# attention3: the sum of the softmax weights over both key halves, taken by TensorE instead of GpSimd

## The chip, the cores and the metric

The kernel runs on one NeuronCore of a Trainium2 chip. A core has five engines that run their own instruction streams and meet at semaphores: TensorE (PE, matrix products), VectorE (DVE), ScalarE (ACT), GpSimd (POOL) and SyncE (SP, which here only issues DMAs). TensorE writes to PSUM (eight banks), the others read PSUM or SBUF. The metric is the device time of one execution in microseconds; less is better.

## The reference, cut to what matters

The program is a stack of four layers of cross-attention and feed-forward on x of shape (16, 64, 256), each added to x after a layer norm. The change touches only the last attention, with 8 heads of width 8 in a channel-first layout:

```python
def _L3_xattn_ref(q, k, v, gamma):
    qh = q.reshape(B, h, dq, Lq)          # B 16, h 8, dq 8, Lq 256
    kh = k.reshape(B, h, dq, Lk)
    vh = v.reshape(B, h, dv, Lk)
    qk = jnp.einsum('bhdq,bhdl->bhql', qh, kh) * scale
    sm = jax.nn.softmax(qk, axis=-1)
    ret = jnp.einsum('bhql,bhdl->bhdq', sm, vh)
    return gamma * ret.reshape(B, Dv, Lq)

x = x + _L3_xattn_ref(_layernorm(x), ctx_2048, ctx_2048, L3_xattn_gamma)
```

So each query position needs, over 256 keys, the exponentials of its scores, their products with the values, and their plain sum, by which the result is divided.

## The kernel before, in words

`attention3` is one stage between the feed-forward `ffn2` and the last stage `ffn3`; all engines meet at its start and its end. It works on 64 units (`NP`). A unit is two groups of heads (`e_` 0 and 1), and each has 256 keys, held as two key halves of 128 partitions (`KD` = 2), against 256 queries. Eight units (`UT`) make a tile j of 128 rows of x; there are eight tiles.

For every unit there are two products on TensorE. First `top_scores` (a helper, L1762) makes queries x keys, so that VectorE can take the maxima over the keys (`top`, L1774). When a tile has its eight, they are transposed (`turn_tops`, L1768, copied by `turned`, L1779) and go by DMA to DRAM and back as one more row of the queries (`tops_of`). Then `exp_scores` (L2168) makes keys x queries with the maximum already subtracted, and ScalarE takes the exponential of a 128x1024 tile (L2222) into `e`, a ring of `NE` = 6 units.

The list `products` fixes the order on TensorE: exponent scores of unit i and maxima scores of unit i + 14 (`AHEAD`) alternate, with one turn for each tile. All these share `NB` = 3 double banks, so the n-th product waits in `free_banks` until its consumer has read product n - 3. When the maxima have run out, about three quarters of the way, only exponent scores are left.

Between the products TensorE runs `values(pair, step)` (L2187) for pairs of units: steps 0 and 1 multiply the two key halves of `e` with the values (`values_of`), and step 2 multiplies with ones (`ones_of`) what GpSimd has added up: L2136 adds the two key halves of a whole unit, 128x512 fp32, into the buffer `both`. Each step is four matmuls of 32 columns of weights (one for each quadrant of the output rows) and 256 columns of data in fp32, which appear in the trace as eight instructions each. After an odd i >= 3 comes step 0, after the following product step 1, after the next even i step 2. Step 2 ends the pair with `s_o`, which frees the pair's slots in `e`, and, after four pairs, releases VectorE's division: `invert` (L2234, reciprocal of the sums in PSUM), then `result` (L2241, product in PSUM times the reciprocal; L2243, the addition to x, both inputs in SBUF).

GpSimd also lays the values for the tile after next (`lay_values`, L2113, eight small copies) after unit 5 of a tile, and splits the normalized x of the late tiles into bf16 parts (`split_late`, L2125 and L2128).

Of the kernel before, what the change touches and what calls it, by code (L numbers as in the profile page):

```python
# [19 lines left out]
ALU = mybir.AluOpType  # L20
# [4 lines left out]
B, S, D = 16, 64, 256  # L25
# [5 lines left out]
KD = D // P  # L31
# [2020 lines left out]
def attention3(nc, sems, m, bank, given):  # L2052
# [6 lines left out]
    NB = 3  # L2059
    NE = 6  # L2060
    AHEAD = 2 * UT - 2
    SPLIT_LATE = (2, 6, 10, 14)
    NORM_LATE = 3

# [9 lines left out]
    with ExitStack() as ctx:  # L2074
# [7 lines left out]
        values_of = sb("a3_values", [P, 2, KD, 4, 4 * QUAD])  # L2082
        ones_of = sb("a3_ones", [P, 4 * QUAD])
        e = sb("a3_e", [P, NE, 2, KD, D])
        both = m.spare[:, 0:NE * 2 * D].rearrange("p (i e n) -> p i e n", i=NE, e=2)
        inv = sb("a3_inv", [P, D])
        root = sb("a3_sqrt_warm", [P, 1])
        y = sb("a3_y", [P, D])
# [1 line left out]
        s_rest = sems("a3_parts_rest")  # L2090
        s_sT = sems("a3_exp_scores")
        s_exp = sems("a3_exp")
        s_both = sems("a3_e_both")
        s_o = sems("a3_out")
        s_inv = sems("a3_inv")
        s_y = sems("a3_y")
# [3 lines left out]
        with nc.Block() as block:  # L2100
            @block.gpsimd
            def _(pool):
                nc.gpsimd.memset(values_of[:, :, :, :, :], 0.0).then_inc(s_values, 1)  # L2103
                nc.gpsimd.memset(ones_of[:, :], 0.0).then_inc(s_values, 1)
                pool.wait_ge(s_values, 2)
                for l in range(4):
                    nc.gpsimd.memset(ones_of[:, l * WIDE:l * WIDE + N3], 1.0).then_inc(s_values, 1)
                def lay_values(j):
                    if j >= 2:
                        pool.wait_ge(s_o, (j - 1) * UT // 2)  # L2110
                    for k in range(KD):
                        for l in range(4):
                            ins = nc.gpsimd.tensor_copy(  # L2113
                                values_of[:, j % 2, k, :, l * WIDE:l * WIDE + N3],
                                m.ctxT[:, k, j * P:(j + 1) * P].rearrange("p (q l d) -> p q l d", l=4, d=N3)[:, :, l, :])
                    ins.then_inc(s_values, 1)

                def split_late(j):
                    own = j - HT
                    xn = norms[1].xn[:, own, :]  # L2120
                    pool.wait_ge(norms[1].s_xn, own + 1)
                    for n, c in enumerate(at):
                        if n:
                            pool.wait_ge(s_rest, 2 * own + n)
                        nc.gpsimd.tensor_copy(late_parts[:, own, c, :], xn).then_inc(s_parts_late, 1)  # L2125
                        if n < 2:
                            pool.wait_ge(s_parts_late, 3 * own + n + 1)
                            nc.gpsimd.tensor_tensor(xn, xn, late_parts[:, own, c, :], ALU.subtract).then_inc(s_rest, 1)  # L2128

                lay_values(0)  # L2130
                lay_values(1)
                for i in range(NP):
                    pool.wait_ge(s_exp, i + 1)
                    if i >= NE:
                        pool.wait_ge(s_o, (i - NE) // 2 + 1)
                    nc.gpsimd.tensor_tensor(both[:, i % NE, :, :], e[:, i % NE, :, 0, :], e[:, i % NE, :, 1, :], ALU.add).then_inc(s_both, 1)  # L2136
                    if i in SPLIT_LATE:
                        split_late(HT + SPLIT_LATE.index(i))
                    if i % UT == 5 and i > UT and i // UT + 1 < NT:
                        lay_values(i // UT + 1)  # L2140
# [12 lines left out]
            def _(pe):  # L2153
# [18 lines left out]
                def values(pair, step):  # L2172

                    j, l = pair // 4, pair % 4
                    if step == 0:
                        pe.wait_ge(s_exp, 2 * pair + 2)
                        if l == 0:
                            pe.wait_ge(s_values, 6 + j + 1)
                            if j >= 2:
                                pe.wait_ge(s_y, j - 1)  # L2180
                    if step == 2:
                        pe.wait_ge(s_both, 2 * pair + 2)
                    for quad in range(4):
                        s_, e_ = quad // 2, quad % 2
                        at = (2 * pair + s_) % NE
                        left, right, of = (ones_of, both[:, at, e_, :], 1) if step == 2 else (values_of[:, j % 2, step, quad, :], e[:, at, e_, step, :], 0)
                        mm = nc.tensor.matmul(bank[6 + j % 2][quad * QUAD:(quad + 1) * QUAD, of * D:(of + 1) * D],  # L2187
                                              left[:, l * QUAD:(l + 1) * QUAD], right,
                                              start=(l == 0 and step == 0), stop=(l == 3 and step > 0),
                                              skip_group_check=True)  # L2190
                    if step == 2:
                        mm.then_inc(s_o, 1)

                for n, (kind, i) in enumerate(products):
# [6 lines left out]
                    elif kind == "turn":  # L2201
                        free_banks(n)
                        given.turn_tops(pe, i, bank[2 * (n % NB)])
                    else:
                        exp_scores(n, i)
                        if i >= 3:
                            values((i - 3) // 2, 0 if i % 2 else 2)
                            if i + AHEAD >= NP and i % 2:
                                values((i - 3) // 2, 1)
                values(NP // 2 - 2, 2)  # L2210
                for step in range(3):
                    values(NP // 2 - 1, step)

            @block.scalar
# [453 lines left out]
```

## Time and profile before

| | before |
|---|---|
| median of 3 runs | 943.39 us (942.07 to 943.89) |
| the profiled execution | 942.82 us, span 941.0 us |
| granted TensorE clock, mean | 0.813 |
| busy over the span: PE, DVE, ACT, POOL | 737.7, 741.0, 524.5, 287.0 us |
| exponentials L2222, 64 times | 65.0 us |
| GpSimd's additions L2136, 64 times | 80.6 us |
| reductions to maxima L1774, 64 times | 76.5 us |

The span runs from the first to the last instruction of the core. Busy shares are averages over all stages; what the change is worth is decided inside `attention3`, which fills the stretch from 642.7 to 762.2 us of the span. In views of the trace "PE" are matmuls and "PEld" weight loads, which overlap them. A row of a timeline has its start, its length, engine, line, operation, output<-inputs and a count of merged instructions; a bracket at its end says how long the engine stood idle before and what ended that.

### The profile page before, as it was taken

To read this page: it belongs to the slowest core of one execution; us is meant where nothing else is said; L and a number is where in the kernel's file an instruction comes from. 1 tells how busy PE (TensorE), PEld (TensorE's weight loads), DVE (VectorE), ACT (ScalarE), POOL (GpSimd) and SP (SyncE) were. 2 spreads that over 40 slices of the span, in tenths; PEclk is the share of its full clock that TensorE was granted. 3 is DMA by queue.
4 is the path that set the end of the run, shared out by engine and by line. 5 is a ranking of instruction groups with operands and counts; after the bars stand their busy time and mean duration, and the time that the engine had idled before them with its cause. 6 is when DMAs were issued, how large, how long until landed. Compare 5 with 4: busy or idle time off the path is not lost. (4 is left out here: it accounts for less than half of the span.)

```text
span 941.0 us, 15494 instructions
## 1 busy us (share of the span) xinstructions
PE 737.7 (78%) x5679; PEld 488.9 (52%) x5679; DVE 741.0 (79%) x1312; ACT 524.5 (56%) x825; POOL 287.0 (30%) x350
## 2 busy tenths in 40 slices
PE   5976646777786747985659998996798849899997
PEld 4764412333332334763548886772222225788886
DVE  5897669999999976988959767767788684787776
ACT  1495348887787845853446655444745643334332
POOL 2810067766667640001000000005988830000000
PEclk9978955555555557996869999997989979999999
DMA  9368135655665620120000298200211011111101
GB/s 319 119 114 162 48 65 84 110 102 102 101 102 88 103 46 12 34 46 12 0 1 1 52 164 140 51 1 2 69 37 36 3 53 33 52 51 51 35 17 46
DMA packets 150076, 62.68 MB, mean 67 GB/s; under 512 B 118896, under 2 KB 145648, under 8 KB 150000
## 3 DMA queue, kind: packets, MB, share of 16 engines
q1 hardware_dynamic: 148784, 61.39, 31.2%
q8 instruction: 45, 0.74, 0.3%
q10 hardware_dynamic: 1216, 0.30, 0.1%
q14 instruction: 31, 0.25, 0.1%
HBM read 26.67 MB, written 7.41 MB: 36 GB/s over the span
## 5 line engine op out<-in xcount | busy, mean ns | idle before, releaser
L1022 ACT ACTIVATE a_probs_pair<-banks,a_bias,a_qscale 128x1024 uint8<-128x1024 f32 x128 | 154.5, 1209 | 41.1 <-DVE a_bias L1070 35.1
L1066 DVE TENSOR_REDUCE a_top<-banks 128x1 f32<-128x1024 f32 x128 | 155.6, 1216 | 10.8 <-PE banks L921 10.8
L905 POOL CAST a_probsT<-a_probs_pairT 128x1024 bf16<-128x1024 uint8 x128 | 128.7, 1044 | 56.1 <-DMA a_probs_pairT<-a_probs_pair 29.4
L921 PE MATMUL banks<-kT,a_qT 48*128 48x512 bf16 x256 | 77.4, 605 | 56.8 <-ACT a_probs_pair L1022 53.6
L1774 DVE TENSOR_REDUCE a_negtop<-banks 128x4 bf16<-128x1024 f32 x64 | 76.5, 1215 | 21.9 <-PE banks L1762 21.9
L2222 ACT ACTIVATE a_e<-banks 128x1024 f32<-128x1024 f32 x64 | 65.0, 1024 | 43.9 <-PE banks L2168 42.6
L2136 POOL TENSOR_TENSOR w2T<-a_e 128x512 f32<-128x512 f32 x64 | 80.6, 1281 | 14.7 <-ACT a_e L2222 14.4
L921 PEld LDWEIGHTS banks<-kT,a_qT 48*128 48x128 bf16 x256 | 13.3, 101 | 92.8 <-ACT a_probs_pair L1022 83.6
L932 PEld LDWEIGHTS banks<-v,a_probsT 128*128 128x128 bf16 x1024 | 35.4, 105 | 45.2 <-issue 23.0
L2502 DVE SCALAR_TENSOR_TENSOR x<-banks,f_comb,x 128x256 f32<-128x256 f32 x128 | 55.5, 477 | 0.2 <-PE banks L2383 0.2
L2416 ACT ACTIVATE f_silu<-banks 128x512 f32<-128x512 f32 x34 | 20.3, 597 | 61.1 <-PE banks L2352 61.1
L1898 PE MATMUL banks<-f_xT_high,f_w_high 128*128 128x512 f32 x128 | 51.9, 405 | 2.7 <-DVE f_xT_low L1988 2.7
L2352 PE MATMUL banks<-f_xT_high,f_w_high 128*128 128x512 f32 x136 | 53.9, 396 | 0.0
L2352 PE MATMUL banks<-f_xT_low,f_w_high 128*128 128x512 f32 x136 | 53.5, 394 | 0.0
L2352 PE MATMUL banks<-f_xT_high,f_w_low 128*128 128x512 f32 x136 | 53.2, 391 | 0.0
L2103 POOL MEMSET a_values<- 128x2048 f32 x1 | 1.8, 1810 | 163.4 <-POOLq L68 163.4
L1898 PE MATMUL banks<-f_xT_low,f_w_high 128*128 128x512 f32 x128 | 51.6, 403 | 0.0
L1898 PE MATMUL banks<-f_xT_high,f_w_low 128*128 128x512 f32 x128 | 51.2, 400 | 0.0
L2441 DVE TENSOR_TENSOR f_h<-f_silu,banks 128x512 f32<-128x512 f32 x34 | 23.4, 687 | 30.4 <-ACT f_silu L2416 30.4
L932 PE MATMUL banks<-v,a_probsT 128*128 128x16 bf16 x1024 | 44.6, 176 | 2.1 <-POOL a_probsT L905 2.1
L2383 PE MATMUL banks<-f_w_high,f_h_high 128*128 128x256 f32 x136 | 38.9, 286 | 4.9 <-DVE f_h_low L2445 4.9
L1909 PE MATMUL banks<-f_w_high,f_h_high 128*128 128x256 f32 x128 | 37.8, 295 | 6.3 <-DVE f_h_low L2027 6.3
(319 smaller groups left out, 1880.1 us busy)
## 6 DMA issues: line engine op xcount, KB each, us to landing
f_w_raw<-in_L_ffn_experts_gate_up SPq DMA_DIRECT2D x16, 256.0 KB, 2.7
k_parts_dram<-a_kop SPq DMA_DIRECT2D x4, 768.0 KB, 10.4
a_kop<-k_parts_dram SPq DMA_DIRECT2D x2, 1536.0 KB, 19.0
w2T<-in_L_ffn_w_gating SPq DMA_DIRECT2D x2, 1024.0 KB, 11.4
f_w_raw<-in_L_ffn_experts_down SPq DMA_DIRECT2D x16, 128.0 KB, 2.8
q_parts_dram<-a_parts SPq DMA_DIRECT2D x16, 96.0 KB, 2.3
w_packed<-q_parts_dram SPq DMA_DIRECT2D x8, 192.0 KB, 3.4
q_parts_dram<-a_parts_late SPq DMA_DIRECT2D x16, 96.0 KB, 1.9
```

What stands on the lines that cost most here:

```text
L905: nc.gpsimd.tensor_copy(aT[:, k % NV, e_, :, :].rearrange("p c q -> p (c q)"), twoT[:, k % NA, :, :].rearrange("p c q -> p (c q)").bitcast(U8)
L921: mm = nc.tensor.matmul(bank[2 * (u % NS) + c][:, :], qT[rows, j % 2, h, :], m.kT[rows, h, :], start=True, stop=True)
L932: mm = nc.tensor.matmul(bank[6][:, at:at + N1], aT[:, u // 2 % NV, u % 2, c, :], m.v1[:, c, h * N1:(h + 1) * N1], start=(c == 0), stop=(c ...
L1022: nc.scalar.activation(two[:, k % NA, :].bitcast(U8).rearrange("p (n two) -> p n two", two=2)[:, :, u % 2], m.two_banks[u % NS][:, :], ACT ...
L1066: nc.vector.tensor_reduce(top[:, at], m.two_banks[u % NS][:, :], X, ALU.max, negate=True).then_inc(s_top, 1)
L1774: self.nc.vector.tensor_reduce(self.neg[:, self.row_of(i), :], two_banks[:, :].rearrange("p (i n) -> p i n", n=D), X, ALU.max, negate=True ...
L1898: mm = nc.tensor.matmul(bank[2 * gu + n % 2][:, :], left, right, start=(i == 0), stop=(i == len(ops) - 1))
L2136: nc.gpsimd.tensor_tensor(both[:, i % NE, :, :], e[:, i % NE, :, 0, :], e[:, i % NE, :, 1, :], ALU.add).then_inc(s_both, 1)
L2222: nc.scalar.activation(e[:, i % NE, :, :, :].rearrange("p e c n -> p (e c n)"), m.two_banks[place["exp", i]][:, :], ACT.Exp, scale=N3 ** - ...
L2352: mm = nc.tensor.matmul(bank[2 * gu + n % 2][:, :], left, right, start=(i == 0), stop=(i == len(ops) - 1))
L2383: mm = nc.tensor.matmul(bank[4 + 2 * (n % 2) + j // 2][:, (j % 2) * D:(j % 2 + 1) * D], left, right.rearrange("p k f -> p (k f)"), start=( ...
L2502: ins = nc.vector.scalar_tensor_tensor(m.x_all[:, t, :], out, comb[:, t, expert - 1:expert], m.x_all[:, t, :], ALU.mult, ALU.add)
```

## The change

TensorE multiplies both key halves of `e` with the ones itself, in two steps (2 and 3) where there was one, and both add up in the same PSUM region. The sum of a pair is complete at `LAST` = 3. GpSimd's addition, its semaphore `s_both` and the buffer `both` are gone, and with them TensorE's wait on that semaphore ahead of step 2; GpSimd still waits for each exponential, so that its copies and splits keep their places.

```diff
--- before.py
+++ after.py
@@ -2059,6 +2059,7 @@
     NB = 3
     NE = 6
     AHEAD = 2 * UT - 2
+    LAST = 2 * KD - 1
     SPLIT_LATE = (2, 6, 10, 14)
     NORM_LATE = 3
 
@@ -2082,7 +2083,6 @@
         values_of = sb("a3_values", [P, 2, KD, 4, 4 * QUAD])
         ones_of = sb("a3_ones", [P, 4 * QUAD])
         e = sb("a3_e", [P, NE, 2, KD, D])
-        both = m.spare[:, 0:NE * 2 * D].rearrange("p (i e n) -> p i e n", i=NE, e=2)
         inv = sb("a3_inv", [P, D])
         root = sb("a3_sqrt_warm", [P, 1])
         y = sb("a3_y", [P, D])
@@ -2090,7 +2090,6 @@
         s_rest = sems("a3_parts_rest")
         s_sT = sems("a3_exp_scores")
         s_exp = sems("a3_exp")
-        s_both = sems("a3_e_both")
         s_o = sems("a3_out")
         s_inv = sems("a3_inv")
         s_y = sems("a3_y")
@@ -2131,9 +2130,6 @@
                 lay_values(1)
                 for i in range(NP):
                     pool.wait_ge(s_exp, i + 1)
-                    if i >= NE:
-                        pool.wait_ge(s_o, (i - NE) // 2 + 1)
-                    nc.gpsimd.tensor_tensor(both[:, i % NE, :, :], e[:, i % NE, :, 0, :], e[:, i % NE, :, 1, :], ALU.add).then_inc(s_both, 1)
                     if i in SPLIT_LATE:
                         split_late(HT + SPLIT_LATE.index(i))
                     if i % UT == 5 and i > UT and i // UT + 1 < NT:
@@ -2178,17 +2174,16 @@
                             pe.wait_ge(s_values, 6 + j + 1)
                             if j >= 2:
                                 pe.wait_ge(s_y, j - 1)
-                    if step == 2:
-                        pe.wait_ge(s_both, 2 * pair + 2)
                     for quad in range(4):
                         s_, e_ = quad // 2, quad % 2
                         at = (2 * pair + s_) % NE
-                        left, right, of = (ones_of, both[:, at, e_, :], 1) if step == 2 else (values_of[:, j % 2, step, quad, :], e[:, at, e_, step, :], 0)
+                        part, of = step % KD, step // KD
+                        left, right = ones_of if of else values_of[:, j % 2, part, quad, :], e[:, at, e_, part, :]
                         mm = nc.tensor.matmul(bank[6 + j % 2][quad * QUAD:(quad + 1) * QUAD, of * D:(of + 1) * D],
                                               left[:, l * QUAD:(l + 1) * QUAD], right,
-                                              start=(l == 0 and step == 0), stop=(l == 3 and step > 0),
+                                              start=(l == 0 and step == 0), stop=(l == 3 and part > 0),
                                               skip_group_check=True)
-                    if step == 2:
+                    if step == LAST:
                         mm.then_inc(s_o, 1)
 
                 for n, (kind, i) in enumerate(products):
@@ -2205,10 +2200,13 @@
                         exp_scores(n, i)
                         if i >= 3:
                             values((i - 3) // 2, 0 if i % 2 else 2)
-                            if i + AHEAD >= NP and i % 2:
+                            if i % 2 == 0:
+                                values((i - 3) // 2, LAST)
+                            elif i + AHEAD >= NP:
                                 values((i - 3) // 2, 1)
-                values(NP // 2 - 2, 2)
-                for step in range(3):
+                for step in range(2, LAST + 1):
+                    values(NP // 2 - 2, step)
+                for step in range(LAST + 1):
                     values(NP // 2 - 1, step)
 
             @block.scalar
```

In the middle of the stage, TensorE's rows (the maxima of unit i + 14 at L1762, exponent scores at L2168, values and ones at L2187) stood so before:

```order
L2187 MATMUL banks<-a_e,a_values 32x256 x4
L2168 MATMUL banks<-w2T,a_kop 128x256 x4
L2187 MATMUL banks<-w2T,a_ones 32x256 x4
L1762 MATMUL banks<-a_kop,w2T 128x256 x4
L2168 MATMUL banks<-w2T,a_kop 128x256 x4
L2187 MATMUL banks<-a_e,a_values 32x256 x4
```

and stand so now, with line numbers some four lower:

```order
L2182 MATMUL banks<-a_e,a_values 32x256 x4
L2164 MATMUL banks<-w2T,a_kop 128x256 x4
L2182 MATMUL banks<-a_e,a_ones 32x256 x8
L1762 MATMUL banks<-a_kop,w2T 128x256 x4
L2164 MATMUL banks<-w2T,a_kop 128x256 x4
L2182 MATMUL banks<-a_e,a_values 32x256 x4
```

Nothing changes places; the step with ones has twice the matmuls and reads `e` itself.

On GpSimd, from the copies of tile 2's values to the end of the stage, stood before:

```order
L2113 COPY a_values<-ctxT 128x4x8 x8
L2136 TENSOR_TENSOR w2T<-a_e 128x512
L2125 CAST a_parts_late<-w_packed 128x256
L2128 TENSOR_TENSOR w_packed<-w_packed,a_parts_late 128x256
L2125 CAST a_parts_late<-w_packed 128x256
L2128 TENSOR_TENSOR w_packed<-w_packed,a_parts_late 128x256
L2125 CAST a_parts_late<-w_packed 128x256
L2136 TENSOR_TENSOR w2T<-a_e 128x512 x7
L2113 COPY a_values<-ctxT 128x4x8 x8
L2136 TENSOR_TENSOR w2T<-a_e 128x512 x8
```

and now:

```order
L2112 COPY a_values<-ctxT 128x4x8 x8
L2124 CAST a_parts_late<-w_packed 128x256
L2127 TENSOR_TENSOR w_packed<-w_packed,a_parts_late 128x256
L2124 CAST a_parts_late<-w_packed 128x256
L2127 TENSOR_TENSOR w_packed<-w_packed,a_parts_late 128x256
L2124 CAST a_parts_late<-w_packed 128x256
L2112 COPY a_values<-ctxT 128x4x8 x40
```

The additions (`w2T` is the memory in which `both` lies) are gone from between the splits and the copies. The last row merges the copies of five tiles, which still wait each for its exponential.

## Rows read from the trace of the kernel before

**Rows 1.** Stage in stretches: width, each engine's busy us (x), PEclk, DMA share, GB/s

```profile
656.98:666.61 9.63, 8.94 (x125) 3.15 (x122) 7.07 (x6) 7.88 (x13) 9.23 (x11) 0.98 0.34 84
666.61:683.39 16.78, 12.06 (x166) 4.11 (x162) 12.35 (x12) 9.90 (x14) 16.20 (x27) 1.00 0.22 49
683.39:698.38 14.99, 14.75 (x165) 4.49 (x162) 13.06 (x12) 7.62 (x8) 13.04 (x18) 0.77 0.24 55
698.38:712.97 14.59, 11.93 (x166) 4.12 (x163) 12.77 (x12) 8.21 (x9) 11.47 (x17) 1.00 0.25 58
712.97:727.56 14.59, 11.92 (x166) 4.12 (x163) 12.78 (x12) 8.20 (x9) 11.48 (x17) 1.00 0.01 2
727.56:742.14 14.58, 11.92 (x165) 4.11 (x162) 12.77 (x12) 8.20 (x9) 11.47 (x17) 1.00 0.01 2
742.14:749.14 7.00, 5.89 (x90) 2.28 (x87) 3.27 (x4) 5.36 (x6) 6.59 (x14) 1.00 0.02 5
749.14:762.19 13.05, 11.25 (x160) 4.07 (x160) 9.31 (x3) 7.98 (x8) 12.36 (x11) 1.00 0.01 1
684.60:691.40 6.80, 6.66 (x55) 1.69 (x53) 6.16 (x7) 2.52 (x3) 5.70 (x6) 0.50 0.02 5
```

**Rows 2.** Timeline of PE, the cycle that begins at 712.97

```profile
717.43 0.40 PE L1762 MATMUL banks<-a_kop,w2T 48*128 48x256 bf16 x4 [1.45 <-DVE a_negtop L1774]
717.66 0.39 PE L2168 MATMUL banks<-w2T,a_kop 49*128 49x256 bf16 x4
...
720.35 0.40 PE L1762 MATMUL banks<-a_kop,w2T 48*128 48x256 bf16 x4
721.96 0.40 PE L2168 MATMUL banks<-w2T,a_kop 49*128 49x256 bf16 x4 [1.21 <-DVE a_negtop L1774]
```

**Rows 3.** Timeline of DVE, the same cycle

```profile
714.55 1.75 DVE L2234 RECIPROCAL a_inv<-banks 128x256 f32<-128x256 f32 x1
716.22 1.16 DVE L1774 TENSOR_REDUCE a_negtop<-banks 128x4 bf16<-128x1024 f32 x1
...
717.88 1.23 DVE L1774 TENSOR_REDUCE a_negtop<-banks 128x4 bf16<-128x1024 f32 x1 [0.39 <-PE banks L1762]
719.02 0.48 DVE L2241 SCALAR_TENSOR_TENSOR a_y<-banks,gamma,a_inv 128x256 f32<-128x256 f32 x1
719.53 1.23 DVE L2243 TENSOR_TENSOR x<-x,a_y 128x256 f32<-128x256 f32 x1
720.69 2.34 DVE L1774 TENSOR_REDUCE a_negtop<-banks 128x4 bf16<-128x1024 f32 x2
```

**Rows 4.** Timeline of PE, exponent scores alone

```profile
744.73 1.07 PE L2187 MATMUL banks<-a_e,a_values 128*32 128x256 f32 x16
745.73 0.40 PE L2168 MATMUL banks<-w2T,a_kop 49*128 49x256 bf16 x4
746.06 0.64 PE L2187 MATMUL banks<-w2T,a_ones 128*32 128x256 f32 x8
746.63 0.40 PE L2168 MATMUL banks<-w2T,a_kop 49*128 49x256 bf16 x4
```

**Rows 5.** Timeline of PE, the first step with ones

```profile
655.96 1.08 PE L2187 MATMUL banks<-w2T,a_ones 128*32 128x256 f32 x8
```

**Rows 6.** Timeline of PE, the longest wait for GpSimd

```profile
682.82 0.64 PE L2187 MATMUL banks<-w2T,a_ones 128*32 128x256 f32 x8 [2.55 <-POOL w2T L2136]
```

**Rows 7.** Instructions on x: line, operation, count, ns min/median/max, first and last start

```profile
L2243 DVE TENSOR_TENSOR x<-x,a_y x8: 424/1226/7069, 673.2 to 764.6; 128x256 f32<-128x256 f32 x8
...
L111 DVE TENSOR_SCALAR w_packed<-x,a_ln_moments,a_ln_rstd x4: 403/403/854, 648.1 to 649.5; 128x256 f32<-128x256 f32 x4
```

**Rows 8.** Timeline of POOL, the cycle that begins at 712.97

```profile
719.20 1.28 POOL L2136 TENSOR_TENSOR w2T<-a_e 128x512 f32<-128x512 f32 x1 [1.38 <-ACT a_e L2222]
720.42 1.47 POOL L2113 COPY a_values<-ctxT 128x32 f32<-128x32 f32 x8
```

**Rows 9.** Timeline of PE, the wait for the last row of maxima

```profile
749.14 0.40 PE L2168 MATMUL banks<-w2T,a_kop 49*128 49x256 bf16 x4 [1.11 <-DMA w2T<-neg_top_dram]
```

## The prediction

> **What bounds the stage now.** The chain of waits that ended last reaches back only into the last stage, so I read `attention3` by stretches first, then by the timelines of PE and DVE. In [rows 1] a stretch of four pairs of units begins where TensorE starts the maxima scores that stand just ahead of a division. The reader is to see three nearly equal stretches of 14.59 us with PE busy 11.9 and DVE busy 12.8: neither is full, they wait for each other in turn. [Rows 2] show where. A pair in which TensorE waits for nothing takes 720.35 - 717.43 = 2.92 us. The other two waits of the cycle come after VectorE's extra work: 1.45 us at 717.43, after the reciprocal, and 1.21 us at 721.96, after the addition to x. Counted from start to start, the pair with the reciprocal takes 717.43 - 712.97 = 4.46 us, 1.54 above a free pair, and the third, 14.59 - 4.46 - 2 x 2.92 = 4.29 us, 1.37 above it. Both times TensorE may not start a product before VectorE has read the one three places earlier.
>
> Two stretches are longer. The one from 666.61 takes 16.78 us, since TensorE stood 2.55 us for GpSimd's sum [rows 6]: GpSimd was busy for 16.20 of 16.78 us [rows 1]. The one from 683.39 takes 14.99, with the clock granted at one half (1.2 instead of 2.4 GHz) from 684.60 to 691.40 [rows 1], just behind that idle time.
>
> **What is added.** 32 pairs get one more step of four matmuls. Its price stands in [rows 4], clock 1.00: a single step takes 746.63 - 746.06 = 0.57 us until the next product starts, two steps in a row 745.73 - 744.73 = 1.00. The second step beside the first costs 0.43 us. The new step stands directly behind its like, so I take 0.43; the ends are 0.43 and 0.57, the lone step. A free pair becomes 3.35 us. All 32 together are 13.8 us of TensorE work.
>
> The Trainium skill (TensorEngine Tiling (Array Packing), Key Properties) says that changing the tiling mode drains the array, while tiles of one mode run independently. That the second step is 0.14 us cheaper than the first agrees with it, and by that rule the new step brings no further drain; if it did, about 22 unhidden steps would cost 22 x 0.14 = 3.1 us more.
>
> **What is removed.** GpSimd's 64 additions, TensorE's wait for them, and what they hold up on VectorE. [Rows 7]: the addition to x takes 0.42 us where GpSimd rests and 1.23 in the median; one of the four normalizations at the start takes 0.85 instead of 0.40. [Rows 3, 8] show how: at 719.53 VectorE wants to add, GpSimd has been adding since 719.20, and VectorE is through at 720.76, soon after GpSimd's end at 720.48. The eight copies behind it then take 1.47 us [rows 8]. The Trainium skill (SBUF — State Buffer, on who holds the shared port pair) says that the pair is locked for a whole instruction, and a VectorE instruction with two SBUF inputs blocks against a GpSimd one that reads SBUF. The row at 719.53 agrees; the 7.07 us of one addition in [rows 7] are more than one instruction of GpSimd and are taken up among the rivals.
>
> **The cycle after, step by step.**
> The pair with the reciprocal. VectorE's chain sets it: maxima, reciprocal (1.67 from start to start), maxima again (1.16), then the release [rows 3]. None of it reads what GpSimd touched, so it stays 4.46 us. TensorE's own work grows from 2.92 to 3.35 inside it and is hidden by the 1.54 us of wait. Cost 0.
>
> The pair behind it has no wait now: 3.35, that is +0.43, but its extra step pushes only TensorE; VectorE's row of maxima 717.88, product 719.02 and addition 719.53 keep their places. The exponent scores behind it would start 0.23 us after the maxima scores, as at 717.66 [rows 2]; they start 1.61 after, a wait of 1.38. Of that the added step takes 0.43. The addition shrinks. With GpSimd's addition gone, its eight copies start when the exponential is done, where the addition starts now (719.20), so at 719.53 VectorE meets copies. One of them is 1.47 / 8 = 0.18 us, so I take the addition as 0.42 + 0.16 = 0.58 us, 0.65 less than 1.23. The wait left is 1.38 - 0.43 - 0.65 = 0.30 us. Its ends: 0.14 (addition undisturbed, 0.42) and 0.95 (it waits for all eight copies, to 720.45 or so, and is as late as now).
>
> So a cycle is 4.46 + 3 x 3.35 + 0.30 = 14.81 us.
>
> **The sum**, stretch by stretch of [rows 1]:
> - Start. The normalization is 0.45 us quicker [rows 7] and on TensorE's path. The first added step falls into the half clock: there a lone step takes 656.98 - 655.96 = 1.02 us [rows 5 and 1], so the second about 2 x 0.43 = 0.86. Net +0.4 (0 if the clock rises in time).
> - 656.98 to 666.61, three pairs: 3 x 3.35 = 10.05 against 9.63, +0.4. The stretch held a small wait for GpSimd, which is why it is not more.
> - From 666.61: 14.81 against 16.78, -2.0. The wait for GpSimd goes; late next is TensorE itself.
> - From 683.39: 14.81 against 14.99, -0.2. The half clock goes with the idle time before it; it cost only 0.4 there, since VectorE's reciprocal was in the same place.
> - Three cycles to 742.14: 44.43 against 43.76, +0.7.
> - 742.14 to 749.14: 0. TensorE ends it waiting 1.11 us for a DMA [rows 9], which VectorE started after a reciprocal and the copy of the maxima. From that the chain is unchanged, and TensorE with three steps more would be there after 5.9 - 0.2 + 3 x 0.43, some 6.7 to 7.0 us, so just under cover. If the cover fails, up to +0.3.
> - 749.14 to 762.19: exponent scores 0.33 us each (746.06 - 745.73), steps as above. One product and a double step, 1.33; three times two products and two double steps, 3 x 2.66 = 7.98; the last product and eight steps in a row, 0.33 + 0.57 + 7 x 0.43 = 3.91, with 0.07 for the end of the last. In all 13.29 against 13.05, which had waits for GpSimd in it: +0.2.
>
> Sum +0.4 + 0.4 - 2.0 - 0.2 + 0.7 + 0 + 0.2 = -0.5 us. On the profiled execution of 942.82 (span 941.0) that is 942.3; the median of the runs is 0.57 above the profiled one, so on 943.39 it is **942.9 us**. ScalarE keeps its pace (65 us of exponentials in 119), and the ring `e`, freed one step later, has a unit or two to spare. The last stage begins alike.
>
> So 13.8 us of added work cost almost nothing: 5 of 32 steps lie under the reciprocal, 5 more mostly under the addition's wait, 3 under the DMA, and the rest is paid by the waits for GpSimd.
>
> **The rivals.**
> Slower, by starvation: VectorE's addition does not get between GpSimd's copies. For it speaks the 7069 ns in [rows 7], where GpSimd's additions stood back to back; against it that six other additions got in at GpSimd's next boundary (median 1226 ns). The place is the third pair of five cycles; the wait is then 0.95 instead of 0.30, 5 x 0.65 = +3.3, time 946.2. It decides from an addition of about 1.1 us on. The skill's rule of the lock (SBUF — State Buffer) alone would let VectorE in after one instruction, and leave my sum. Chance 0.22.
>
> Slower, by the price of the step: 0.57 instead of 0.43 wherever it is not hidden (3 + 15 + some 4 at the end), 22 x 0.14 = +3.1, time 946.0; or waits that do not absorb at all, 13.8 less some 3.5 of GpSimd's waits, 953. Against both stand [rows 4] and the slack of 1.54. Chance 0.08 together.
>
> Faster, by the clock: TensorE works at the half clock up to 656.98, where a step takes 1.02 instead of 0.57. If a busier TensorE got the full clock one or two pairs sooner it saves up to 2 us; with the undisturbed addition, 5 x 0.16 = 0.8 more, time 940.4. Against it: VectorE's normalizations make the early pauses, and they stay. Chance 0.18.
>
> That the change leaves GpSimd's work in place, or a wait for it, is excluded by its rows in the order: none of the 64 additions is left.
>
> **Chances and range.** Forecast 0.52. Within 0.2% (1.9 us, about what the measurement tells from no change) holds the forecast with a wait left of 0.14 to about 0.7 us in each cycle. Same 0.52, slower 0.22 + 0.08 = 0.30, faster 0.18. The range reaches into both neighbours: 940.8 to 946.4; the likeliest case alone has 941.7 to 944.3.
>
> **What would show it.** PE rows of ones with 16 instructions and 1.07 us; free pairs of 3.35 us; 4.46 us at each reciprocal; L2243 with a median near 0.6 us (over 1.1 is the starvation); no wait for POOL; stretches of 14.8 us, the second no longer different; the clock at 1.00 from about 657 on. Wrong would be a stage (119.5 us from 642.7 to 762.2) that is over 122 or under 117.5 us long, or a new half clock inside it.

## The result, and the profile after

The changed kernel is faster, by 0.3%: 939.31 us in the median of 20 runs (936.22 to 940.80) against 942.30 for 20 runs of the kernel before (939.02 to 944.63); the ratio is 0.997, with a 95% interval of 0.9959 to 0.9981. So it gains some 2.8 us, between 1.8 and 3.9. The prediction said 942.9 on a kernel before of 943.39, with no change as the likeliest case, and its range began at 940.8: the measured time lies below it. (The three runs of before that it started from lay 1.1 us above the median of the twenty. On its own base of 943.39 the ratio would give 940.6, still just below the range.)

The profiled execution took 940.08 us, span 938.3. Its span is 2.7 us shorter than that of before. The same stretches of the attention as in [rows 1], then the way into the last stage:

```profile
658.22:668.25 10.03, 10.03 (x148) 3.86 (x145) 7.07 (x6) 7.58 (x12) 2.53 (x5) 1.00 0.35 80
668.25:682.91 14.66, 13.64 (x197) 5.15 (x193) 12.08 (x12) 9.79 (x15) 6.52 (x18) 1.00 0.26 57
682.91:697.61 14.70, 13.66 (x198) 5.17 (x195) 12.11 (x12) 8.23 (x9) 1.46 (x8) 1.00 0.24 55
697.61:712.30 14.69, 13.65 (x198) 5.15 (x194) 12.11 (x12) 8.18 (x9) 1.46 (x8) 1.00 0.27 58
...
741.68:748.36 6.68, 6.68 (x105) 2.77 (x102) 2.70 (x4) 5.12 (x6) 1.26 (x8) 1.00 0.01 2
748.36:761.65 13.29, 13.29 (x212) 5.84 (x208) 2.67 (x3) 8.32 (x9) 0.00 (x0) 1.00 0.01 2
761.65:765.97 4.32, 0.00 (x0) 0.00 (x0) 2.67 (x4) 0.04 (x1) 0.00 (x0) 0.77 0.00 0
765.97:775.47 9.50, 3.67 (x16) 3.27 (x17) 7.45 (x27) 6.67 (x12) 0.00 (x0) 0.57 0.47 130
775.47:782.50 7.03, 7.03 (x17) 1.52 (x17) 1.05 (x2) 1.87 (x2) 0.00 (x0) 1.00 0.16 54
782.50:938.30 155.80, 145.18 (x824) 127.20 (x824) 117.33 (x238) 55.12 (x87) 0.00 (x0) 0.98 0.13 40
```

The last four of them answer to these of the kernel before, in the same view: from TensorE's last step of the attention to VectorE's first statistics, from there to the router's first matmul, the router's matmuls, and the rest.

```profile
762.19:766.84 4.65, 0.00 (x0) 0.00 (x0) 2.67 (x3) 0.04 (x1) 0.00 (x0) 0.60 0.00 0
766.84:776.35 9.51, 3.68 (x17) 3.28 (x18) 7.46 (x27) 6.67 (x12) 0.00 (x0) 0.50 0.43 130
776.35:785.26 8.91, 8.91 (x17) 1.73 (x17) 1.04 (x2) 1.87 (x2) 0.00 (x0) 0.79 0.13 43
785.26:941.00 155.74, 145.17 (x824) 127.26 (x824) 117.29 (x238) 55.09 (x87) 0.00 (x0) 0.99 0.14 40
```

What the reader is to see: the cycles of four pairs are all alike, 14.66 to 14.70 us, with PE busy 13.65 of them instead of 11.92; no half clock is left inside the attention behind its first 15 us; and the third line from the end, the router, takes 7.03 us at the full clock where it took 8.91 with a mean clock of 0.79. That last one lies in a stage that the change does not touch.

The budget of the 2.7 us, in differences of after to before:

| stretch | predicted | measured |
|---|---|---|
| up to the first maxima scores (642.77 to 643.60) | 0 | +0.8 |
| start, to the first pair behind a step with ones | +0.4 | +0.4 |
| three pairs | +0.4 | +0.4 |
| first cycle | -2.0 | -2.1 |
| second cycle | -0.2 | -0.3 |
| three cycles | +0.7 | +0.3 |
| to the unit that needs the last row of maxima | 0 | -0.3 |
| the end | +0.2 | +0.2 |
| from TensorE's last step to the last stage | 0 | -0.3 |
| last stage | 0 | -1.8 |
| sum | -0.5 | -2.7 |

One cycle after, TensorE first, then VectorE, then GpSimd:

```profile
716.77 0.40 PE L1762 MATMUL banks<-a_kop,w2T 48*128 48x256 bf16 x4 [1.02 <-DVE a_negtop L1774]
717.00 0.39 PE L2164 MATMUL banks<-w2T,a_kop 49*128 49x256 bf16 x4
...
719.11 1.07 PE L2182 MATMUL banks<-a_e,a_ones 128*32 128x256 f32 x16
720.11 0.39 PE L1762 MATMUL banks<-a_kop,w2T 48*128 48x256 bf16 x4
720.52 0.40 PE L2164 MATMUL banks<-w2T,a_kop 49*128 49x256 bf16 x4
```

```profile
715.55 1.16 DVE L1774 TENSOR_REDUCE a_negtop<-banks 128x4 bf16<-128x1024 f32 x1
...
718.35 0.47 DVE L2239 SCALAR_TENSOR_TENSOR a_y<-banks,gamma,a_inv 128x256 f32<-128x256 f32 x1
718.86 0.47 DVE L2241 TENSOR_TENSOR x<-x,a_y 128x256 f32<-128x256 f32 x1
719.25 3.83 DVE L1774 TENSOR_REDUCE a_negtop<-banks 128x4 bf16<-128x1024 f32 x3
```

```profile
718.69 1.46 POOL L2112 COPY a_values<-ctxT 128x32 f32<-128x32 f32 x8 [13.23 <-ACT a_e L2220]
```

The step with ones is one run of 16 instructions, 1.07 us, and the next product starts 1.00 after it began, as read from [rows 4]. The free pair is 720.11 - 716.77 = 3.34. Behind the reciprocal TensorE still waits (1.02). The addition at 718.86 falls among the eight copies that started at 718.69 and takes 0.47 instead of 1.23 [rows 3].

### The profile page after: what moved, and what is told of

Its sections match the earlier page's. It is cut to its first block and busy times, and to the rows that moved or that the text cites. A ratio compares the mean times of both kernels' runs of the same rounds, so it can differ in the third digit from the quotient of the medians.

```text
span 938.3 us, 15915 instructions
## 1 busy us (share of the span) xinstructions
PE 745.0 (79%) x5931; PEld 495.3 (53%) x5935; DVE 730.0 (78%) x1312; ACT 524.7 (56%) x825; POOL 207.1 (22%) x286
## 5 line engine op out<-in xcount | busy, mean ns | idle before, releaser
L2182 PE MATMUL banks<-a_e,a_values 128*32 128x256 f32 x512 | 40.1, 397 | 0.0
L2381 PE MATMUL banks<-f_w_high,f_h_low 128*128 128x256 f32 x136 | 38.9, 286 | 0.0
```

Of the source, the lines that this page charges most:

```text
L2381: mm = nc.tensor.matmul(bank[4 + 2 * (n % 2) + j // 2][:, (j % 2) * D:(j % 2 + 1) * D], left, right.rearrange("p k f -> p (k f)"), start=( ...
```

## The experiments

The stage is measured below from its first maxima scores to the start of its last reciprocal (of its first half, where it is split, for the first figure of that kernel), the way out from there to the first statistics of the last stage, and the last stage from there to the end of the span. Where a kernel was profiled twice both stand.

| kernel | stage | way out | last stage | time to before, 95% interval |
|---|---|---|---|---|
| before (two profiles) | 119.49, 119.45 | 4.59, 4.57 | 174.2, 174.3 | 0.9998 (0.9984 to 1.0012) |
| after (two profiles) | 118.11, 117.90 | 4.25, 4.25 | 172.3, 172.3 | 0.9970, 0.9972 (0.9960 to 0.9985) |
| step_only | 122.45 | 4.57 | 174.5 | 1.0043 (1.0026 to 1.0060) |
| additions_gone | 111.47 | 4.25 | 172.3 | 0.9880 (0.9858 to 0.9902) |
| reciprocal_split | 115.60 | 4.26 | 174.6 | 0.9965 (0.9951 to 0.9979) |
| last_stage_late | 118.10 | 5.91 | 174.2 | 1.0014 (0.9996 to 1.0031) |
| start_busy | 116.65 | 4.26 | 174.1 | 0.9966 (0.9948 to 0.9984) |
| after_busy | 118.31 | 4.33 | 172.3 | 0.9970 (0.9954 to 0.9987) |
| before_busy (two profiles) | 120.83, 119.37 | 4.66, 4.66 | 172.3, 174.2 | 1.0007 (0.9993 to 1.0022) |
| spare_semaphore | 118.12 | 4.27 | 172.3 | one run, 940.97 us |
| best | 114.50 | 4.33 | 172.4 | 0.9943 (0.9923 to 0.9963) |

What comes before the attention varies between executions, whatever the kernel: its first maxima scores began between 639.5 and 645.0 us. So spans are compared from there on: 298.2 us for before, both times, and 294.7 and 294.5 for after, 3.6 us less.

**step_only**: the added step without the removal.

```diff
                     pool.wait_ge(s_exp, i + 1)
+                    if i >= NE:
+                        pool.wait_ge(s_o, (i - NE) // 2 + 1)
+                    nc.gpsimd.tensor_tensor(both[:, i % NE, :, :], e[:, i % NE, :, 0, :], e[:, i % NE, :, 1, :], ALU.add).then_inc(s_both, 1)
...
                         act.wait_ge(s_o, (i - NE) // 2 + 1)
+                        act.wait_ge(s_both, i - NE + 1)
```

> TensorE takes both key halves as in the changed kernel, but GpSimd keeps its 64 additions (their sum is read by nobody; ScalarE waits for them before it overwrites a slot of e). Theory 1 (the change is a trade of 0.43 us of TensorE a pair against what GpSimd's additions hold up): the addition to x again takes about 1.2 us, the wait behind it is about 0.9 instead of 0.2 us, so three of the five cycles take 15.3 to 15.5 us instead of 14.69; the second one again about 16.5 since GpSimd has 16.2 us of work in it; the stage, from the first maxima scores to the last reciprocal, is 122 to 124 us long against 118.1 after and 119.5 before, and the time is 2 to 4 us above the kernel before. Theory 2 (the additions cost nothing but the one long wait, what moved the time lies elsewhere): cycles of 14.7 us, time within 1 us of the changed kernel.

Measured 945.53 us, 1.0043 of before, some 4 us more. The instructions on x:

```profile
L2247 DVE TENSOR_TENSOR x<-x,a_y x7: 661/1232/6246, 675.9 to 760.0; 128x256 f32<-128x256 f32 x7
...
L111 DVE TENSOR_SCALAR w_packed<-x,a_ln_moments,a_ln_rstd x4: 400/402/854, 649.8 to 651.2; 128x256 f32<-128x256 f32 x4
```

and two reciprocals of neighbouring cycles with the addition between them:

```profile
702.11 1.75 DVE L2238 RECIPROCAL a_inv<-banks 128x256 f32<-128x256 f32 x1
...
707.09 1.23 DVE L2247 TENSOR_TENSOR x<-x,a_y 128x256 f32<-128x256 f32 x1
...
717.56 1.75 DVE L2238 RECIPROCAL a_inv<-banks 128x256 f32<-128x256 f32 x1
```

The additions are back at 1232 ns in the median and one of 6.2 us, the late normalization at 854, and a cycle is 717.56 - 702.11 = 15.45 us, in the forecast band of 15.3 to 15.5. Theory 1 holds; the first cycle with a division, where 16.5 was expected, took 15.7. So with TensorE's work the same, GpSimd's additions cost 15.45 - 14.69 = 0.76 us a cycle, which is what VectorE's addition to x has lost, 1.23 - 0.47. The wait that ScalarE got in this kernel ends none of its idle time in the trace.

**additions_gone**: the removal without the added step. The kernel leaves out the sum over the second key half, so it shows a price and is no candidate.

```diff
-    LAST = 2 * KD - 1
+    LAST = KD
...
-                            if i % 2 == 0:
-                                values((i - 3) // 2, LAST)
-                            elif i + AHEAD >= NP:
+                            if i % 2 and i + AHEAD >= NP:
```

> GpSimd's additions are gone and TensorE still makes one step with ones, over the first key half only: the sum over the second key half is left out. Theory 1: a cycle is 4.46 + 2 x 2.92 + 2.92 and a wait of about 0.6 behind the addition to x, 13.9 us against 14.59 before and 14.69 after; no wait for GpSimd; three pairs at the start 8.8 us, the end 10.7 to 11 us. In sum 9 to 11 us less than before, so that the added step, by difference, costs the changed kernel about 7 to 8 of its 13.8 us. Theory 2 (the steps are mostly hidden, the removal is worth little): 3 to 5 us less than before.

Measured 931.11 us, 0.988 of before: 11 us less, at the upper end of the forecast. Its cycle, in the timeline of TensorE:

```profile
712.37 0.40 PE L1762 MATMUL banks<-a_kop,w2T 48*128 48x256 bf16 x4 [1.45 <-DVE a_negtop L1774]
...
716.12 0.40 PE L2164 MATMUL banks<-w2T,a_kop 49*128 49x256 bf16 x4 [0.45 <-DVE a_negtop L1774]
...
726.19 0.40 PE L1762 MATMUL banks<-a_kop,w2T 48*128 48x256 bf16 x4 [1.45 <-DVE a_negtop L1774]
```

726.19 - 712.37 = 13.82 us. The wait behind the reciprocal is 1.45 as in [rows 2], the one behind the addition has fallen from 1.21 to 0.45, and the added step takes 0.43 of the first and fills most of the second (after: 1.02 and 0.18). By difference of the two kernels the added steps cost 118.0 - 111.5 = 6.5 us of the stage, of 13.8 us of work; 7 to 8 were expected. The difference is net of idle time and half clock that only the shorter kernel has: its first two cycles with a division took 14.65 and 14.50 us instead of 13.82 (a half clock in one, 0.59 us of waiting for a row of maxima in the other), and it waited 1.30 us for the last row. The additions cost 122.45 - 118.0 = 4.5 with the steps in place, and 119.5 - 111.5 = 8.0 without them. In this order the trade is 8.0 against 6.5; in the other, 122.45 - 119.5 = 3.0 for the steps against 4.5.

**after_again, before_again**: second profiles.

> The changed kernel once more, for a second profile and more times. Theory 1 (stage): the stage is again 118.1 us long from the first maxima scores to the last reciprocal, whatever the last stage does. Clock theory (the 1.8 us that the last stage was shorter in the profile of after are not a property of the change but of where the granted clock rose in that execution): in some execution the sixteen matmuls of the router take 8 to 9 us again instead of 7.03, at the half clock, and the time varies by about 2 us with it. Rival: the router takes 7.03 us in every profile of a kernel without the additions.

> The kernel before once more, for a second profile. Clock theory: the stage is again 119.5 us from the first maxima scores to the last reciprocal, with the router between 6.96 and 9.1 us according to where the granted clock rises. If the half clock inside the stage, just behind the wait for GpSimd's sum, is there again, it belongs to that wait; if not, it was that execution's.

The stages repeat to 0.2 us and the last stages to 0.1, and so does the half clock inside the attention of before, both times in the stretch from 41.8 us after the first maxima scores, 2 us behind the long wait for GpSimd's sum. That alone does not show that it belongs to that wait. In before_busy (below) TensorE waited as long, and the clock stayed full in the stretch behind it:

```profile
683.79 0.64 PE L2187 MATMUL banks<-w2T,a_ones 128*32 128x256 f32 x8 [2.55 <-POOL w2T L2136]
```

```profile
684.60:691.40 6.80, 5.35 (x77) 1.92 (x75) 6.17 (x7) 3.19 (x4) 6.08 (x6) 1.00 0.02 5
```

And additions_gone, where TensorE never waits for GpSimd, has a half clock in its first cycle with a division:

```profile
670.43:673.83 3.40, 3.40 (x30) 0.75 (x28) 2.60 (x4) 2.52 (x5) 1.46 (x8) 0.52 0.16 35
```

So the wait is neither enough nor needed for a half clock in the attention. The expectation that the router would vary from one execution to the next failed for both: it took 7.0 us twice after and 8.8 to 8.9 twice before. What varies is what comes before the attention.

**last_stage_late**: the router's clock.

```diff
+        pause = sb("f3_pause", [P, D])
...
+                nc.vector.reciprocal(pause[:, :], bank[0][:, 0:D])
                 for half in range(HALVES):
                     norms[half].vector_stats(nc, dve, m.x_all[:, half * HT:(half + 1) * HT, :])
```

> The changed kernel with one more reciprocal of 128x256 (1.75 us, read by nobody) at the head of VectorE's part of the last stage. It moves the transposes of that stage to where they stand in the kernel before, counted from the first maxima scores of the attention (128.8 us instead of 127.1). Clock theory (where the transposes stand decides whether the full clock is granted before or in the router): the router takes 8.8 to 8.9 us instead of 6.96, the last stage is 3.5 us longer than after, not 1.7. Rival (the longer router of before comes from GpSimd's additions or the shape of the stage before it): the router stays 6.96 us and the last stage is 1.7 us longer.

Measured 942.60 us, 1.0014 of before, so some 4 us more than after (0.9970) for 1.75 us of added VectorE work. The end of the transposes and the router, by stretches:

```profile
774.00:777.08 3.08, 1.97 (x10) 1.60 (x9) 2.30 (x4) 2.78 (x6) 0.00 (x0) 0.50 0.11 4
777.08:786.00 8.92, 8.92 (x16) 1.68 (x16) 1.05 (x2) 1.87 (x3) 0.00 (x0) 0.77 0.13 45
```

The router is back at 8.9 us with a mean clock of 0.77 (before: 8.9 and 0.79), in a kernel that has the change. From the last reciprocal of the attention on, it is 3.6 us longer than after: 1.7 for the reciprocal and 1.9 for the clock. That shows that the 1.9 us of the last stage come with when it begins, and neither with GpSimd's additions nor with any work of its own. TensorE's pause ahead of the transposes grew too here, from 9.03 to 10.64 us, but it does not decide: it was 9.04 us in reciprocal_split and start_busy as well, and their routers were long. Counted from the first maxima scores, the transposes began at 120.4, 123.5, 126.9 to 127.3 and 130.2 us in the profiles with a short router, and at 124.6, 125.6, 128.7 to 128.8 and 131.7 us in those with a long one.

**after_busy, before_busy**: TensorE kept at work on the way into the last stage.

```diff
                 for step in range(LAST + 1):
                     values(NP // 2 - 1, step)
+                for _i in range(50):
+                    nc.tensor.matmul(bank[0][:, 0:P], m.identb[:, :], m.identb[:, :], start=True, stop=True, skip_group_check=True)
...
             @block.tensor
             def _(pe):
+                for _i in range(44):
+                    nc.tensor.matmul(bank[0][:, 0:P], m.identb[:, :], m.identb[:, :], start=True, stop=True, skip_group_check=True)
```

> The changed kernel with 50 small matmuls of 128 columns (bf16 identity times itself, read by nobody) behind the last step with ones and 44 more at the head of TensorE's part of the last stage, so that TensorE has work while VectorE and ScalarE finish the attention and make the layer norm. Clock theory (the last stage's length turns on whether the full clock is granted before the router's matmuls begin): no half clock in the first microseconds of the last stage, its transposes take about 2 instead of 3.7 us and the router 6.96, so 1 to 2 us under the changed kernel, and a narrower spread of times. Rival (the clock does not follow TensorE's work there): the same half clock and the same time.

> The kernel before with the same small matmuls at the same two places. Clock theory: the router takes 6.96 instead of 8.84 us, 2 to 4 us less than the kernel before. Its distance to after_busy is then what the change does in its own stage alone: 1.4 us to the last reciprocal and 0.3 at the stage's end, so 1.5 to 2.2 us. Rival (the 2.8 us are all the stage's): a distance of 2.5 to 3 us.

> The kernel before with small matmuls at the head of the last stage once more, one look. In the first profile the half clock stood in the fourth cycle of the attention instead of the second, and the stage took 120.8 instead of 119.5 us. If where it falls is fixed by the program, it stands there again; if it depends on the execution, it stands elsewhere or is gone, and the stage takes 119.0 to 119.5 us.

Both missed. after_busy gained nothing: its last stage is 172.3 us as without the small matmuls, and its transposes still took 3.6 us. The full clock lasted until 770.6 us, where in after it had ended at 764.0, but TensorE had run out of small matmuls 2.1 us ahead of the transposes, and these met the half clock again. before_busy was to be 2 to 4 us under before and is level (1.0007). Its two profiles differ: in one the last stage took 172.3 us and the attention 120.8, with a half clock in the fourth cycle; in the other 174.2 and 119.4, with the half clock in the second. The stretch of the half clock in the first:

```profile
719.80:726.60 6.80, 6.64 (x60) 1.47 (x52) 5.00 (x5) 2.39 (x3) 5.12 (x11) 0.50 0.02 4
```

So matmuls of this kind and number do not hold the clock up through the transposes and the router, and the same program can have its half clock in either place. Why it moved is open; the small matmuls come after both places. Faster transposes would not have helped either: in before_busy_again they took 2.70 us instead of 3.68, mostly at the full clock, and the router began 4.79 us after their start, as in every kernel here. The distance of after_busy to before_busy, 0.9970 against 1.0007, is 3.5 us: more than the stage alone and no support for the 1.5 to 2.2 that were expected.

**spare_semaphore**: the way out.

```diff
         s_y = sems("a3_y")
+        s_spare = sems("a3_spare")
```

> The changed kernel with one more semaphore that nobody uses, in place of the s_both that the change took away. From the last reciprocal to the first statistics of the last stage pass 4.57 to 4.59 us in the kernels with GpSimd's additions and 4.25 without. If the clearing of one more semaphore costs that, it is 4.5 to 4.6 us here; if GpSimd's part does, it stays 4.25.

4.27 us: the 0.3 us do not come from clearing one semaphore more. They go with GpSimd's additions (4.57 and 4.59 with them, 4.25 to 4.27 without, where the way out is otherwise the same); what in them does it was not tried.

**reciprocal_split**: what bounds the cycle after.

```diff
-                def invert(j):
+                def invert(j, c):
...
-                    nc.vector.reciprocal(inv[:, :], out[:, D:2 * D]).then_inc(s_inv, 1)
+                    nc.vector.reciprocal(inv[:, c * P:(c + 1) * P], out[:, D + c * P:D + (c + 1) * P]).then_inc(s_inv, 1)
...
-                        invert(i // UT - 1)
+                        invert(i // UT - 1, 0)
+                    elif i > UT and i % UT == 4:
+                        invert(i // UT - 1, 1)
```

> The changed kernel with the reciprocal of a tile made in two halves of 128 columns, one after unit 3 and one after unit 4, with one reduction to maxima between them. Theory 1 (the pair with the reciprocal takes 4.46 us because VectorE's reciprocal of 1.67 us stands between two maxima, TensorE's own work there is 3.50): the pair falls to 3.5 to 3.7 us, a cycle from 14.69 to 13.7 to 13.9, the time by 4 to 5 us under the changed kernel. Rival (two small reciprocals have fixed costs or only move the wait to the next pair): a cycle of 14.4 to 14.7 and under 1.5 us gained.

The timeline of TensorE over one cycle:

```profile
713.52 0.39 PE L1762 MATMUL banks<-a_kop,w2T 48*128 48x256 bf16 x4 [0.22 <-DVE a_negtop L1774]
...
717.58 0.40 PE L2164 MATMUL banks<-w2T,a_kop 49*128 49x256 bf16 x4 [0.28 <-DVE a_negtop L1774]
...
727.71 0.40 PE L1762 MATMUL banks<-a_kop,w2T 48*128 48x256 bf16 x4 [0.22 <-DVE a_negtop L1774]
```

The wait behind the reciprocal falls from 1.02 to 0.22, the pair from 4.46 to 3.67, as theory 1 said; but 0.28 comes back behind the addition, and a cycle is 727.71 - 713.52 = 14.19, between the forecasts (13.7 to 13.9, and 14.4 to 14.7). The stage is 2.5 us shorter to its first half reciprocal, and the time is level with after (0.9965) where 4 to 5 us less were expected: its last stage takes 174.6 us, the router 9.25. The gain in one stage was given back by the clock in the next.

**start_busy**: the half clock at the stage's start.

```diff
+    FILL = {3: 18, 4: 4, 5: 4, 7: 14}
...
                 for n, (kind, i) in enumerate(products):
+                    for _i in range(FILL.get(n, 0)):
+                        nc.tensor.matmul(bank[7][:, 0:P], m.identb[:, :], m.identb[:, :], start=True, stop=True, skip_group_check=True)
```

> The changed kernel with 40 small matmuls in TensorE's pauses among the first products of the attention, and nothing else. Clock theory: the full clock is granted some 7 to 10 us earlier than 14.6 us after the first maxima scores, the first steps with values and ones take 0.64 and 1.07 instead of 1.08 and 1.93 us, the stage is 1.5 to 2.5 us shorter, and the last stage shifts with it and may fall on either side (172.3 or 174.5 us). Rival (VectorE sets the pace there): under 0.7 us.

The timeline of TensorE at the start:

```profile
643.02 1.88 PE L2192 MATMUL banks<-identb 128*128 128x128 bf16 x18
...
648.47 1.67 PE L2192 MATMUL banks<-identb 128*128 128x128 bf16 x14
650.14 0.40 PE L2165 MATMUL banks<-w_packed,a_kop 49*128 49x256 bf16 x4
...
653.42 1.07 PE L2183 MATMUL banks<-a_e,a_ones 128*32 128x256 f32 x16
```

From 650.14 on the products take 0.40 us, the full clock's length, and the first step with ones 1.07 instead of the 1.93 that it took after. The stage is 1.4 us shorter than after (1.5 to 2.5 expected). And the last stage falls on the other side, 174.1 us, as its two stretches at the transposes and the router show:

```profile
768.00:772.66 4.66, 3.54 (x16) 3.14 (x17) 3.09 (x7) 4.36 (x9) 0.00 (x0) 0.50 0.47 149
772.66:781.47 8.81, 8.81 (x17) 1.66 (x17) 1.05 (x2) 1.87 (x2) 0.00 (x0) 0.79 0.11 40
```

Time 0.9966, level with after.

**best**: the three together (the split reciprocal, the small matmuls at the start and on the way out).

> The changed kernel with the reciprocal in two halves, the small matmuls at the head of the last stage, and 40 more in the pauses of TensorE among the first products of the attention (18, 4, 4 and 14). Sum of the parts: the split reciprocal shortens the stage by 1.4 us and its end by 0.9 (its profile), the head of the last stage by 3.4 against the split kernel (transposes 1.5, router 2.3 less 0.4 for the rest), the first products at the full clock by 1.5 to 2.5: 4 to 6 us under the changed kernel, near 934. Rival (fillers delay what stands behind them, or the clock rises no earlier): 937 to 939.

Measured 937.14 us, 0.9943 of before (0.9923 to 0.9963), about 2 to 2.5 us under after: the fastest kernel here that computes the whole result, and half of what was expected. The stage is 114.50 us to the first half reciprocal, 3.5 less than after, and the last stage stays at 172.4. The forecast had added 3.4 us for the head of the last stage, which its last stage could not give: against after it had nothing to gain there.

## Why the prediction missed

**Right, by its own steps.** The price of a step, 0.43 us beside its like: the run of 1.07 us and free pairs of 3.34. The pair with the reciprocal, 4.46 us by VectorE's chain: unchanged, the step hidden in its wait (1.45 to 1.02). The start (+0.4), the three pairs (+0.4), the first cycle (-2.1 against -2.0) with the wait for GpSimd's sum gone and TensorE itself late next, and the end (13.29 against 13.29). The half clock of the second cycle was gone too, but the reason given, that it goes with the idle time before it, is not borne out: before_busy had the same idle time and no half clock behind it. The starvation rival fell: no addition to x took over 0.5 us. The Trainium skill's rule of the lock (SBUF — State Buffer, Who interferes with whom) gives the same, and the 0.47 us at 718.86 agree: VectorE got in behind one copy. The 7.07 us of [rows 7] do not fit one instruction of waiting, and this case has a second example in step_only (6.2 us), again where GpSimd's additions stood back to back at the end: both times VectorE was through only 0.3 us after the whole run of additions had ended. An addition among copies was never held so. The rival of an earlier full clock at the stage's start did not come either: the first step with ones took 1.93 us. Two prices of rivals were off in the working: eight copies from 719.20 end at 720.67, not 720.45, so a wait for all of them would have been about 1.3 us, not 0.95; and 942.9 - 2 - 0.8 is 940.1, not 940.4. Either way this faster rival, with its chance of 0.18, lay below the range given, 940.8.

**Wrong, the term "the last stage begins alike".** It was put at 0 and measured -1.8 us, the largest part of the miss. Inside the last stage nothing is faster but the router's sixteen matmuls, 7.03 instead of 8.91 us, since the granted clock had risen before them. In before the clock rose 3.8 us into the router, at 780.2, and after at 774.2, while the transposes ran. Every kernel's last stage took either 172.3 to 172.4 or 174.1 to 174.6 us, and last_stage_late moved the changed kernel from one to the other with 1.75 us of delay. Later by 1.7 us is thus worse by 3.6, and earlier is not always better: reciprocal_split and start_busy came earlier than after and lost it again. A forecast of this had to see that the trace of before is at the half clock between the attention and the router (0.60 and 0.50 in its stretches from 762.19 to 776.35), and so put an uncertainty of two microseconds there and not 0; which side a stage falls on was not to be read from one trace.

**Wrong in size.** The wait left behind the addition: 0.30 us forecast, 0.18 measured (720.52 instead of 720.34 for the scores behind 720.11). The addition took 0.47, not 0.58: I had given it a whole copy's length of waiting, and it waited for what was left of one. Over five cycles 0.6 us. The cover of the DMA: put at 0 since the transfer ended last [rows 9]; after, the row had come and TensorE, there after 6.68 us, did not wait. In that execution the store to DRAM was through 1.4 us after its issue, before it was 2.2. That is -0.3, and a scatter of the DMA, not the change: start_busy, which has the change, waited 0.92 us there behind a store that took 3.0, and before_again only 0.56. The way out, -0.3, was not in the sum at all.

**Against the timed runs.** From the attention on, two profiles of each say 3.6 us. The times say 2.8, with 1.8 to 3.9 as the interval. That is compatible; whether every execution without a profile has its clock where the profiled ones have it is not shown, and before_busy shows one program with two such places. The timed runs of last_stage_late lean that way: some 4 us above after, nearer to the 3.6 of its profile than to the 1.75 of its reciprocal, though the intervals do not exclude the smaller figure. So the stage's 1.4 to 1.5 us (0.3 of it that DMA's in the first profile) and the way out's 0.3 are shown and repeated, and of the last stage's 1.9 the mechanism is shown, its share in the median between 0 and all of it.

## What to carry to other kernels

Ask of a removed helper not what it costs itself but whom it holds up: GpSimd's 80.6 us of additions were mostly off the path, and still worth 8.0 us through waits for them (2.55 us the longest) and through VectorE's SBUF additions. Work added to TensorE where it waits for another engine costs what the waits don't cover, 6.5 of 13.8 us here, and that can be summed pair by pair from one trace. And a change of a microsecond in one stage can be doubled or undone at the head of the next, if TensorE comes there from a pause: look at the granted clock on both sides of every stage end, and give the range two microseconds for each.

## What the runs showed of the hardware

- The same sixteen router matmuls took 6.96 to 7.03 us or 8.8 to 9.3, by when the granted clock rose from one half (1.2 GHz) to full (2.4 GHz) relative to them; in every case TensorE had been idle for 9.0 to 10.6 us ahead of some 3.6 us of transposes, or had run small matmuls and paused for 2.1. The Trainium skill (TensorE: Matmul & The Clock Gate, HAM oscillation — how this bites in real kernels) tells of a kernel that falls back to the half clock in each of its waits for DMA and pays for it every time; here one such place is worth 1.9 us.
- A VectorE addition with both inputs in SBUF, among GpSimd's copies of 0.16 to 0.18 us each: 0.42 to 0.47 us. Against a GpSimd addition of 1.27 us: 1.23. Against a run of such additions: 7.07 and 6.25, until the run was over.
- Four fp32 matmuls of 32 columns of weights and 256 of data: 0.43 us behind their like, 0.57 alone between matmuls of another shape.
- A reciprocal of 128x256 from PSUM takes 1.75 us, of 128x128 0.94: cutting it in two costs 0.13 us by these lengths.
